# Third layer of a cross-attention stack: TensorE's visits placed anew, and the reciprocals' transfers queued ahead of the first key part

**Trace summary.** How to read it: one execution, slowest core, us unless ns; L and a number is a source line. 1 busy time by engine, 2 the same in 40 slices (tenths; PEclk the granted TensorE clock), 3 DMA queues, 4 the chain that set the end, 5 groups by cost and what they waited for, 6 DMA issues and landing times. The chain is left out here.

```text
span 4218.8 us, 57424 instructions
## 1 busy us (share of the span) xinstructions
PE 3840.2 (91%) x19776; PEld 2681.4 (64%) x19776; DVE 2248.5 (53%) x4755; ACT 1602.5 (38%) x2985; POOL 791.5 (19%) x441
## 2 busy tenths in 40 slices
PE   7999689999899999989999899999879989748996
PEld 2333278888788877778888788877623333236663
DVE  5777265555655565455555655565356656322331
ACT  2777433223333232233223333232126656613442
POOL 2121121111211112121111211112222232320000
PEclk8999799999999999999999999999979989979998
DMA  7675311010110111211010110111165655256663
GB/s 194 193 207 164 117 56 45 22 45 31 41 45 22 45 47 51 71 45 45 22 45 31 41 45 22 45 38 40 48 172 154 170 148 145 74 149 154 158 163 90
DMA packets 258444, 362.80 MB, mean 86 GB/s; under 512 B 28832, under 2 KB 138688, under 8 KB 257744
## 3 DMA queue, kind: packets, MB, share of 16 engines
q1 hardware_dynamic: 238704, 341.88, 28.8%
q10 hardware_dynamic: 19584, 18.88, 1.4%
HBM read 255.50 MB, written 105.17 MB: 85 GB/s over the span
## 5 line engine op out<-in xcount | busy, mean ns | idle before, releaser
L1374 DVE TENSOR_REDUCE l_nmax<-l_R 128x2 f32<-128x1024 f32 x512 | 608.7, 1220 | 288.3 <-PE l_R L1167 286.9
L2015 ACT ACTIVATE l_probs<-l_S,l_nmax 128x257 f32<-128x257 f32 x512 | 244.4, 477 | 1083.9 <-DVE l_nmax L2202 1081.6
L2100 POOL TENSOR_TENSOR l_w<-l_raw,l_w 128x1024 fp32r<-128x1024 f32 x128 | 305.7, 2389 | 1730.5 <-ACT l_w L1999 1730.5
L1285 ACT ACTIVATE l_pT<-l_R 128x1024 f32<-128x1024 f32 x512 | 510.8, 1025 | 213.1 <-PE l_R L1178 208.3
L2202 DVE TENSOR_REDUCE l_nmax<-l_S 128x1 f32<-128x257 f32 x512 | 214.3, 419 | 248.4 <-PE l_S L1857 245.4
L1857 PE MATMUL l_S<-l_k,l_q 128*128 128x257 f32 x1024 | 305.2, 379 | 2.3 <-DVE l_q L2184 2.3
L1477 PE MATMUL l_G<-l_w,l_ctx_hi 128*128 128x256 f32 x1024 | 305.0, 298 | 0.0
L1477 PE MATMUL l_G<-l_hid_hi,l_w 128*128 128x512 f32 x640 | 276.2, 432 | 22.2 <-DVE l_hid_lo L1685 22.2
L1167 PE MATMUL l_R<-l_ks,l_qs 48*128 48x512 f32 (+1 forms) x1024 | 237.4, 466 | 63.0 <-ACT l_pT L1285 23.4
L1478 PE MATMUL l_G<-l_w,l_ctx_hi 128*128 128x256 f32 x1024 | 289.1, 282 | 0.0
L1479 PE MATMUL l_G<-l_w,l_ctx_lo 128*128 128x256 f32 x1024 | 288.2, 281 | 0.0
(11 more groups left out here) (224 smaller groups left out, 7829.0 us busy)
## 6 DMA issues: line engine op xcount, KB each, us to landing
l_parts<-l_hi SPq DMA_DIRECT2D x128, 256.0 KB, 3.0
l_qs<-l_parts SPq DMA_DIRECT2D x64, 384.0 KB
l_ks<-l_parts SPq DMA_DIRECT2D x64, 384.0 KB
l_parts<-l_lo SPq DMA_DIRECT2D x64, 256.0 KB, 5.5
l_o_rows<-l_oT SPq DMA_DIRECT2D x64, 256.0 KB, 8.4
l_raw<-in_L_xattn_wk_dram SPq DMA_DIRECT2D x32, 512.0 KB
l_raw<-in_L_xattn_wv_dram SPq DMA_DIRECT2D x32, 512.0 KB, 7.1
l_raw<-in_L_xattn_wq_dram SPq DMA_DIRECT2D x32, 512.0 KB, 5.3
```

Source lines behind the costliest of these rows:

```text
L1285: act.activation(pT[:, k % NP, :, :], ring[ring_at["E", n, u] % RING][:, :, :], ACT.Exp, scale=SCALE).then_inc(expd, 1)
L1374: dve.tensor_reduce(nmax[:, hp // 4, hp % 4, :, qt], ring[ring_at["S", n + 1, u] % RING][:, :, :], AX.X, ALU.max, negate=True)\
L2015: act.activation(probs[:, s % 4, :], S[s % 2][:, 0:KEYS], ACT.Exp, bias=nmax[:, s % 4:s % 4 + 1], accum_out=rsum[:, s % 4:s % 4 + 1]).then ...
L2100: pool.tensor_tensor(w[kind][1], r, w[kind][0].bitcast(F32), ALU.subtract).then_inc(w_lo[kind], 1)
```

**Old kernel.**

| what | before |
|---|---|
| time, median of three | 4217.14 us |
| profiled execution, time | 4220.62 us |
| profiled execution, span | 4218.8 us |
| TensorE busy (matmul) | 3840.2 us, 91% |
| VectorE busy | 2248.5 us, 53% |
| ScalarE busy | 1602.5 us, 38% |
| GpSimd busy | 791.5 us, 19% |
| mean granted TensorE clock | 0.951 |

**Computes.**

```python
x = x * mask                                   # 8 batches, 256 channels, 512 positions
mean_x = sum(x) / n_valid
var_x = sum(x * x) / n_valid - mean_x ** 2
xn = (x - mean_x) / sqrt(relu(var_x) + EPS) * mask
q = Wq @ x + bq                                # 16 heads of 16 channels
k, v = Wk @ ctx + bk, Wv @ ctx + bv
attn = softmax(where(kv_mask, (q * scale).T @ k, -inf))
mean = attn @ v
ex2 = attn @ (v * v)
std = sqrt(relu(ex2 - mean * mean))
out = (xn * std + mean) * mask
```

**Patch.** The table of visits of the third layer is replaced, and its reciprocals' transfers stand ahead of the first key part in the queue instead of behind it. The first query piece and the first turned maxima come earlier, the first key piece is split in two (steps 9 and 21), four "O" stand at step 49 where two separate visits stood near it, and the second value piece is at step 52 instead of 46. The pieces computed and the number of "O" are the same.

```diff
     if l2:
-        VISITS = {0: "O", 3: "O", 5: "q0a", 7: "q0b", 10: "O O O O m1", 13: "k0", 15: "O O", 18: "O O", 21: "O",
-                  23: "q1", 26: "k1", 29: "O O O", 32: "v0", 33: "O O", 36: "O O", 39: "O O", 42: "O O", 44: "m0 O",
-                  46: "v1", 48: "O", 51: "O O", 54: "O O", 57: "O O", 60: "O", 62: "O"}
+        VISITS = {1: "q0", 4: "O", 6: "m1 O", 9: "k0a", 10: "O O O O", 13: "O", 15: "O", 18: "O O", 21: "k0b O O", 24: "q1",
+                  26: "O", 29: "k1", 31: "O", 34: "O O", 37: "O", 39: "O", 42: "v0", 44: "O O", 47: "O O", 49: "m0 O O O O",
+                  52: "v1", 53: "O", 55: "O O", 58: "O", 60: "O", 62: "O"}
...
                 maxima_in(n, 1)
-                part("k0", n + 2)
-                reciprocals(n - 1)
+                if l2:
+                    reciprocals(n - 1)
+                    part("k0", n + 2)
+                else:
+                    part("k0", n + 2)
+                    reciprocals(n - 1)
                 part("q1", n + 2)
```

**Effect.** New time over old: 0.9957, so close to no change.

The changed kernel takes 4202.14 us, the median of eleven runs (4195.1 to 4211.55 us); the kernel before took 4219.2 us beside it. The ratio is 0.9957, with a 95% interval of 0.9944 to 0.997: faster by 17 us, or 0.4%. The forecast was 4177 us, within 4150 to 4211 us; the time is inside that range, on the forecast side, but less than half of the forecast gain of 40 us came, and the gain stayed under the 0.5% that had been held likeliest.

A forecast was written before the change was run, and what follows sets the result against it. TensorE was taken to set the third layer's pace, though stalled in every batch; of at most 61 us to come back over six stretches, two thirds, 40 us, were counted, giving 4177 us, between 4150 and 4211.

The forecast's parts named there:

- two stalls in each batch: Third layer: TensorE waits 22.0 us in all for ScalarE's exponentials and 10.3 us for VectorE's move of the maxima.
- the 61 us: Third layer, six stretches of 65 us: the most that can come back, about 10 us each from stalls and low clock.
- run 305: No follow-up run: the 65 us stretch without a stall ran 305 matmuls at clock 1.00, a typical one 257 at 0.92.
- The step that four weighings: Right ahead of ScalarE's roots: four weighings, about 3.6 us at full clock, make TensorE's 3.56 us wait nearly vanish.
- the price of the clip's wait: VectorE's clip waits 3 to 5 us for GpSimd; TensorE sees 2 to 3 us, with some low clock behind it.
- the wait for the maxima's move: Ahead of the second value piece: six TensorE waits, 10.3 us, nearly vanish with four weighings after the maxima.
- The reason given for the clip's longer wait: Between reciprocals and VectorE's clip: five weighings fewer, against GpSimd's chain of 9.3 us, lengthen a wait of 1.68 us.
- The earlier place of the reciprocals in the queue: Third layer's transfer queue: it gives back part of the clip's estimated 3 to 5 us wait; no size given.

**Why the prediction was partly right: two stalls in a slot, one cured and one enlarged.**

The forecast read TensorE as the pacing engine with two stalls in each batch, one at ScalarE's two roots and one at the move of the maxima, each with a stretch at the low clock behind it. That held for the kernel before. From this it made a sum: at most 61 us to be had back, less a third, about 21 us, for a longer wait of VectorE's clip of the variance, which leaves 40 us. Both terms were mis-sized, and the wait at the maxima's move was put down to the wrong cause.

The first term that failed is the 61 us. It came from a stretch of 65 us without a stall, which had run 305 matmuls, against 257 in a typical one. But that stretch (3175 to 3240 us) lies ahead of the layer's first roots at 3250.70 us. In a kernel that has the change and, besides, the clip at step 47 instead of step 43, the clock was 1.00 in all of the layer's middle, and still only 296 matmuls fitted into 65 us once the roots had begun, against 305 ahead of them. At 296 the same sum gives 51 us. The third layer of that kernel became 50 us shorter, up to the next layer's first table load, but 6 us of this do not show in its span; it took 4177.26 us, 46 us less than the kernel before beside it.

The step that four weighings (the value matmuls, "O" in the table) ahead of the roots would cover most of the wait was right. TensorE's wait there fell from 3.56 to 1.36 us, and the two weighings behind it run in 1.91 us instead of 3.63 us. Per slot that is 3.9 us won: 3.56 - 1.36 = 2.2 us of waiting and 3.63 - 1.91 = 1.7 us of slow weighings.

The second term that failed, and with it the main cause of the small gain, is the price of the clip's wait. The forecast said the clip would wait 3 to 5 us for GpSimd, that TensorE would see 2 to 3 us of that "with some low clock behind it", and took a third off the 61 us for it. The clip waited 3.8 us in the mean of six slots, as estimated. But TensorE stood 3.48 us in the slot that was looked at, and the two weighings behind it took 3.39 us instead of 1.91: together 5.0 us. In the mean of six slots it stood 3.2 us (1.99 to 4.65) and lost 1.5 us to slow weighings. With the clip moved later and nothing else, a slot went from 69.2 to 64.0 us, 5.2 us shorter, and the kernel from 4202.14 to 4177.26 us: 25 us, or 29 us when each time is held against the kernel before that was timed beside it. So the main cause of the small gain is shown: VectorE, held at the clip until GpSimd has formed the variance, cannot take the maxima, the score banks stay full, TensorE stands, and the clock falls. That cost 25 to 29 us, more than the change itself brought. In the forecast's sum 61 less 21 made 40; the runs have 46 less 29, which are the measured 17.

A third step failed beside these two. The forecast took the wait for the maxima's move, 10.3 us in all, for one of its own that weighings between the turned maxima and the second value piece would cover. The wait did vanish from that place, but its cause stayed: it was the clip's wait already. With the clip moved later in the old kernel, that wait fell from 8.4 us to nothing with both pieces left where they were, and that kernel took 4201.64 us, 18 us less than the kernel before beside it. So some 3 us per slot (1.60 us of waiting and 1.56 us of a slow value piece) were counted as won, though the same cause, now larger, took them again at another instruction. Between the two kernels with the later clip the change is worth 24 us (4201.64 to 4177.26 us; 28 us by the times beside each), so without the clip, too, it would not have brought 40. The ledger of a slot closes roughly: 3.9 us won at the roots, less the clip's cost grown from 3.2 to 5.0 us, makes 2.1 us (these are single slots), and the measured slots became 2.8 us shorter, from 72.0 to 69.2 us. The 0.7 us that are left were not followed up; the score matmuls behind the roots' stall, which had run slow too (0.80 instead of 0.50 us for a pair), may be some of it.

The reason given for the clip's longer wait, five weighings fewer between the reciprocals and the clip, held: with the early visits of before put back and eleven weighings there again, the clip waited 1.2 us at most. The earlier place of the reciprocals in the queue did give a part back: without it the clip waited 5.1 us instead of 3.8, and the kernel took 4211.45 us.

On the clock, the traces show 0.92 of the full 2.4 GHz granted from 3305 to 3370 us with both stalls, 0.95 there and 0.97 in the next 65 us with the one that was enlarged, 1.00 with neither; at the lower level, 1.2 GHz, a matmul of the weighings takes up to 1064 ns in the trace of before, against a median of 592 ns, and with neither stall none takes over 619 ns. The Trainium skill, "TensorE: Matmul & The Clock Gate", section "HAM oscillation — how this bites in real kernels", says that a wait which comes back in each pass puts the engine back to the low clock in each pass, so that the price of warming is paid as often; the traces agree for the waits at the clip and, before, at the roots, as the clock was back at 1.00 once these were gone, while the wait of 1.34 us at the roots, which still came back in every slot, left it there.

**What to carry to other kernels.**

When a wait names its releaser, ask what that releaser had been doing: the maxima's move that TensorE waited for was late because the same engine had been held by another instruction ahead of it. A shared engine with work in program order turns a wait that is harmless by itself into a stall of the engine that paces; before moving filler work around, place such an instruction where its data are surely there, which in the kernel before was one number, the clip's step, and worth 18 us, as much as the whole change. Take the rate of an undisturbed stretch as a bound only if that stretch holds the same work: here 305 matmuls fitted ahead of the first roots and 296 behind them, both at the full clock. And price a stall of TensorE with the half-pace work behind it, which here added 1.5 us to a stall of 3.5 us and 1.7 us to one of 3.6 us.

**What the runs showed of the hardware that was not expected.**

Short stalls differ in what follows them. In four slots of the kernel before, the waits of 1.60 to 2.30 us for the maxima's move were followed by a value piece of 3.22 to 3.78 us, against 1.99 us at the full clock. In all six slots of the changed kernel up to 3600 us, the waits of 1.34 to 1.36 us at the roots were followed by weighings at the full clock (1.91 us). Length alone does not decide it: near the layer's end, at 3650.42 us, the changed kernel waited 3.31 us, and the weighings behind took 1.97 us.

The turn from exponentials to roots and back holds ScalarE for 3.85 us in the kernel before, from the first table load at 3321.26 us to the next exponential at 3325.11 us: two loads of 1283 ns, a root of 0.30 us and one of 1.04 us, with no gap of over 0.05 us between them. The Trainium skill, "ScalarE: Activation LUTs", section "What ACT_TABLE_LOAD costs", gives 1283 ns for the load, which the trace repeats, and about 1380 ns of drain with each; in this kernel no such time appears beside the loads, and the measured 3.85 us is what had to be covered.
